# A four-layer gated cross-attention and mixture kernel: feeds taken earlier, another order in two fills, larger pieces in one fill of DRAM, and one layer's router rows made inside its attention

### What does this kernel compute?

```python
x = x + tanh(g_xattn[0]) * L0_xattn(layernorm(x), ctx, ctx)           # softmax
x = x + tanh(g_ffn[0])   * L0_ffn(layernorm(x))                       # top 2 of 8, and a shared expert
x = x + tanh(g_xattn[1]) * L1_xattn(layernorm(x), ctx, ctx, mask)     # linear
x = x + tanh(g_ffn[1])   * L1_ffn(layernorm(x))                       # top 1 of 8
x = x + tanh(g_xattn[2]) * L2_xattn(layernorm(x), ctx, ctx, mask)     # softmax, masked
x = x + tanh(g_ffn[2])   * L2_ffn(layernorm(x))                       # top 1 of 8, with a capacity
x = x + tanh(g_xattn[3]) * L3_xattn(layernorm(x), ctx, ctx, masks)    # softmax, masked
x = x + tanh(g_ffn[3])   * L3_ffn(layernorm(x))                       # dense

def L1_xattn(q, k, v, mask):                                          # linear attention
    qp = relu(heads(layernorm(q @ wq) * gamma + beta)) + 1e-6
    kp = (relu(heads(layernorm(k @ wk) * gamma + beta)) + 1e-6) * mask
    vh = heads(layernorm(v @ wv) * gamma + beta) * mask
    kv = einsum('bhnd,bhne->bhde', kp, vh)
    z  = 1 / (einsum('bhnd,bhd->bhn', qp, kp.sum(-2)) + 1e-6)
    out = einsum('bhnd,bhde,bhn->bhne', qp, kv, z).reshape(b, -1, 128) @ dense_w + dense_b
    return layernorm(out) * gamma + beta

def L1_ffn(x):                                                        # tokens, one expert each
    logits = x @ Wr + br
    expert, p = argmax(softmax(logits)), max(softmax(logits))
    return p * (relu(x @ W1[expert] + b1[expert]) @ W2[expert] + b2[expert])
```

### What does the change do?

Five things are changed. In layers 2 and 3, feeds from the third group on are issued about two rounds earlier, with their fetches. The fills of these layers are reordered: GpSimd's clears come first, the first tile's keys and values are made before its norm, the first four tiles' scales are made by VectorE but for their power, and biases are prepared first. The fill of the expert rows writes consecutive rows from one partition. In layer 1, scales, rows, turns and logits of the router move into the linear attention, and the two stages behind it are left out for that layer. Waits and round numbers are adapted.

```diff
 def two_pass_attention(...):
-    ROWS_FROM = 21
+    ROWS_FROM = 22
 # sync
-                if fed and n % 4 == 0 and 8 <= n:
-                    fetch(n // 4 + 2) if n // 4 + 2 < NB // 4 else None
+                if fed and n % 4 == 2 and 6 <= n < 4 * NBLK - 12:
+                    fetch(n // 4 + 3)
 # vector
+            def first_scales():
+                dve.wait_ge(stats_old, BLOCK)
+                four = slice(0, BLOCK)
+                moments(nc, dve, first_part, 0, core.stats[:, 0:BLOCK * 6], core.mean[:, four], core.var[:, four], ...)
+                nc.vector.tensor_scalar(core.var[:, four], core.var[:, four], EPS, None, ALU.add).then_inc(norm_ready, 1)
                 if fed and b == STEPS[0]:
+                    prepare()
+                    out_bias()
                     place_of_padding()
                     keys_on(0)
                 if fed and there(b + 7):
                     old_stats(b + 7)
+                if fed and b + 7 == BLOCK - 1:
+                    first_scales()
 # gpsimd
+            def first_power():
+                pool.wait_ge(norm_ready, 1)
+                nc.gpsimd.tensor_tensor(core.rstd[:, 0:BLOCK], core.var[:, 0:BLOCK], core.minus_half[:], ALU.pow).then_inc(norm_ready, 1)
+            clear()
             for b in STEPS:
-                if b == -3:
-                    clear()
+                if fed and b == -7:
+                    spread_k(0)
...
-                if there(b - 5) and (b - 5) % 4 == 3 and b - 5 < NB - 1:
-                    new_scales((b - 5) // 4)
-                if fed and there(b + 8) and (b + 8) % 4 == 0:
-                    feed_x((b + 8) // 4)
                 if fed and there(b + 7) and (b + 7) % 4 == 3:
-                    norm_scales((b + 7) // 4)
+                    norm_scales((b + 7) // 4) if b + 7 > 3 else first_power()
+                if there(b - 9) and (b - 9) % 4 == 0 and b - 9 < NB - BLOCK:
+                    new_scales((b - 9) // 4)
+                if fed and b == -8:
+                    feed_x(0)
+                if fed and b == -4:
+                    feed_x(1)
+                if fed and 8 <= b + 10 < NB and (b + 10) % 4 == 0:
+                    feed_x((b + 10) // 4)
 # tensor
             for b in STEPS:
+                if fed and b == STEPS[0]:
+                    mix_bias()
+                    keys_values(0)
 def turned_attention(...):      # the same moves; its feeds:
-                if there(b + 9) and (b + 9) % 4 == 0:
-                    feed_x((b + 9) // 4)
+                if 8 <= b + 11 < NB and (b + 11) % 4 == 0:
+                    feed_x((b + 11) // 4)
 def linear_attention(...):
+    LOGITS, TURNED = [Q[:, 0:BLOCK * E], X[:, 0:BLOCK * E]], [K, V]
 # vector: new_row, last_moments and logits_out as in two_pass_attention
             for t in STEPS:
...
                 if here(t):
                     mix_kv(t)
-            dve.wait_ge(stats_new, ROUNDS)
+                if here(t - 5):
+                    for n in range((t - 5) * B4, (t - 4) * B4):
+                        new_row(n)
+            last_moments()
+            for n in range(NB - 2 * B4, NB - B4):
+                new_row(n)
+            logits_out(0)
+            for n in range(NB - B4, NB):
+                new_row(n)
+            for q in range(1, ROUNDS):
+                logits_out(q)
 # gpsimd: new_scales and last_power as in two_pass_attention
                 if here(t - 2):
                     small_y(t - 2)
+                if here(t - 4):
+                    new_scales(t - 4)
+            last_power()
 # scalar
+            def keep_rows(q):
+                wait(act, rowsT_ready, q + 1)
+                wait(act, logit_ready, q - 1)
+                nc.scalar.activation(L.rowsT[q % 2][:], TURNED[q % 2], ACT.Copy).then_inc(rowsT_out, 1)
+                if t == ROUNDS + 1:
+                    keep_rows(0)
+                    keep_rows(1)
+            for q in range(2, ROUNDS):
+                keep_rows(q)
 # tensor: turn_rows and logits as in two_pass_attention
                 if here(t - 1):
                     attend(t - 1)
+                if t - 2 == ROUNDS - 1:
+                    turn_rows(0)
+                    turn_rows(1)
                 if here(t - 2):
                     finish(t - 2)
...
+            for q in range(2, ROUNDS):
+                logits(q - 2)
+                turn_rows(q)
+            logits(ROUNDS - 2)
+            logits(ROUNDS - 1)
 # fill of the expert rows
-                empties.append((core.rows_in[l][at * P:(at + n) * P, :].rearrange("(t p) d -> p t d", p=P),
+                empties.append((core.rows_in[l][at * P:(at + n) * P, :].rearrange("(p t) d -> p t d", p=P),
 # after the attention
-            if l % 2:
+            if l == 3:
                 norm_scale()
                 norm_and_route(nc, sem, core, ffn[l] if l < 3 else dense[3])
```

More of the change, by code:

```diff
@@ L131, in two_pass_attention @@
     fed = raw is not None
[L132 removed]
+    back_in, x_part, x_fed, stats_old, scale_part, norm_ready, key_part, key_ready, first_part = [sem(f"back_in{k}") for k in range(4)], sem("x_part"), sem("x_fed"), sem("stats_old"), sem("scale_part"), sem("norm_ready"), sem("key_part"), sem("key_ready"), sem("first_part")
     new_part, new_ready, rows_ready, rowsT_ready, rowsT_out, logit_ready, logit_out = sem("new_part"), sem("new_ready"), sem("rows_ready"), sem("rowsT_ready"), sem("rowsT_out"), sem("logit_ready"), sem("logit_out")
@@ L295, in _ @@
                     new_row(2 * (b - ROWS_FROM) + 1)
-                if b == -3:
+                if not fed and b == -3:
                     prepare()
-                if b == -2:
+                if not fed and b == -2:
                     out_bias()
@@ L384, in clear @@
                 last.then_inc(zeroed, 1)
+            def first_power():
+                pool.wait_ge(norm_ready, 1)
+                nc.gpsimd.tensor_tensor(core.rstd[:, 0:BLOCK], core.var[:, 0:BLOCK], core.minus_half[:], ALU.pow).then_inc(norm_ready, 1)
+            clear()
             for b in STEPS:
-                if b == -3:
-                    clear()
-                if there(b + 1):
+                if fed and b == -7:
+                    spread_k(0)
+                if there(b + 1) and (b + 1 > 0 or not fed):
                     spread_k(b + 1)
@@ L411, in keep_k_v @@
                 wait(act, kv_ready, n + 1)
-                if there(n + 1):
+                if there(n + 1) and (n > 0 or not fed):
                     wait(act, xT_ready, n + 2)
@@ L442, in _ @@
                     exponentials(b - 2, 1)
-                if there(b + 1):
+                if fed and b == STEPS[0]:
+                    keep_k_v(0)
+                if there(b + 1) and (b + 1 > 0 or not fed):
                     keep_k_v(b + 1)
@@ L498, in turn_x @@
                 wait(pe, xnT_out, n)
-                wait(pe, v_out, n - 1)
+                wait(pe, v_out, 1 if fed and n == 0 else n - 1)
                 nc.tensor.transpose(proj[:, 384:512], core.xn[n % 2][:], core.ident[:]).then_inc(xT_ready, 1)
@@ L551, in project_out, with mix_bias @@
                 nc.tensor.matmul(O[:, 256:384], core.oT[:], w.wo[:], start=True, stop=True).then_inc(y_ready, 1)
+            def mix_bias():
+                pe.wait_ge(bvb_ready, 1)
+                nc.tensor.matmul(O[:, 256:384], B.bvb[:], w.wo[:], start=True, stop=True).then_inc(bo_mixed, 1)
             for b in STEPS:
+                if fed and b == STEPS[0]:
+                    mix_bias()
+                    keys_values(0)
                 scores(b, 0, b - 2)
-                if there(b + 1):
+                if there(b + 1) and (b + 1 > 0 or not fed):
                     keys_values(b + 1)
+                if fed and b == -1:
+                    queries(0)
                 if there(b + 2):
@@ L562, in _ @@
                     project_out(b - 4)
-                if b == -1:
-                    pe.wait_ge(bvb_ready, 1)
-                    nc.tensor.matmul(O[:, 256:384], B.bvb[:], w.wo[:], start=True, stop=True).then_inc(bo_mixed, 1)
+                if not fed and b == -1:
+                    mix_bias()
                 scores(b, 1, b - 2)
-                if there(b + 1):
+                if there(b + 1) and (b + 1 > 0 or not fed):
                     queries(b + 1)
@@ L590, in turned_attention @@
     x_biased, x_new, stats_new = sem("x_biased"), sem("x_new"), sem("stats_new")
-    back_in, x_part, x_fed, stats_old, scale_part, norm_ready, key_part, key_ready = [sem(f"back_in{k}") for k in range(4)], sem("x_part"), sem("x_fed"), sem("stats_old"), sem("scale_part"), sem("norm_ready"), sem("key_part"), sem("key_ready")
+    back_in, x_part, x_fed, stats_old, scale_part, norm_ready, key_part, key_ready, first_part, kv_first = [sem(f"back_in{k}") for k in range(4)], sem("x_part"), sem("x_fed"), sem("stats_old"), sem("scale_part"), sem("norm_ready"), sem("key_part"), sem("key_ready"), sem("first_part"), sem("kv_first")
     B = core.two
```

(91 more changed lines are left out.)

38 lines of the change are left out of this document (23 added, 15 removed).

### Where does the old version spend its time?

How to read it: one execution, slowest core, us unless ns; L and a number is a source line. 1 busy time by engine, 2 the same in 40 slices (tenths; PEclk the granted TensorE clock), 3 DMA queues, 4 the chain that set the end, 5 groups by cost and what they waited for, 6 DMA issues and landing times. The chain is left out here.

```text
span 1619.2 us, 39934 instructions
## 1 busy us (share of the span) xinstructions
PE 1232.0 (76%) x14170; PEld 1000.4 (62%) x14170; DVE 1007.6 (62%) x2413; ACT 785.2 (48%) x2251; POOL 665.2 (41%) x1017
## 2 busy tenths in 40 slices
PE   4899997865999077650657899996089399999878
PEld 3778886545998066550645777775089266666546
DVE  5678884533665657641446777795056489999733
ACT  1545552323665056520433444442066289999842
POOL 3233430673455036506565644641635534443100
PEclk9999997887999579855887999997599589999989
DMA  7950000112221320001332000000131100000001
GB/s 183 229 100 13 14 4 1 45 50 57 70 69 57 109 93 21 1 1 46 98 110 110 17 23 12 11 4 7 47 123 56 59 23 17 17 12 9 2 14 39
DMA packets 100915, 79.83 MB, mean 49 GB/s; under 512 B 11632, under 2 KB 94576, under 8 KB 99824
## 3 DMA queue, kind: packets, MB, share of 16 engines
q1 hardware_dynamic: 91760, 58.86, 14.2%
q0 software_dynamic: 8960, 18.43, 3.4%
HBM read 46.71 MB, written 30.55 MB: 48 GB/s over the span
## 5 line engine op out<-in xcount | busy, mean ns | idle before, releaser
L408 ACT ACTIVATE big<-bankS 128x1024 f32<-128x1024 f32 x128 | 131.1, 1024 | 218.0 <-PE bankS L482 218.0
L1598 POOL DMA_INDIRECT outputs<-big,places x152 | 146.3, 963 | 160.6 <-DVE big L1631 148.1
L1648 ACT ACTIVATE key_on<-bankS,b 128x128 f32<-128x128 f32 x528 | 152.9, 367 | 85.6 <-PE bankS L1666 85.4
L1611 DVE COPY big<-w_big 128x512 f32 (+1 forms) x152 | 60.7, 400 | 198.1 <-PEq L1528 84.8
L210 DVE TENSOR_REDUCE xnT<-bankS 128x8 f32<-128x1024 f32 x128 | 156.4, 1222 | 32.8 <-PE bankS L475 32.6
L475 PE MATMUL bankS<-kz,two 32*128 32x256 f32 x1024 | 155.1, 422 | 12.7 <-ACT two L437 5.1
L482 PE MATMUL bankS<-two 32*128 32x256 f32 x1024 | 150.3, 409 | 6.2 <-issue 5.1
L786 ACT ACTIVATE big<-big,top 128x128 f32<-128x128 f32 x512 | 152.9, 389 | 4.3 <-DVE top L656 4.3
L1666 PE MATMUL bankS<-key_on,big 128*128 128x128 f32 x1056 | 150.5, 284 | 4.6 <-issue 1.8
L1520 POOL DMA_INDIRECT rows_in<-key_neg,slots x128 | 123.5, 965 | 70.2 <-issue 37.8
L1660 PE MATMUL bankT<-ident,big 128*128 128x128 f32 x152 | 43.1, 288 | 136.8 <-DMA big<-rows_in 136.0
(11 more groups left out here) (333 smaller groups left out, 3209.3 us busy)
## 6 DMA issues: line engine op xcount, KB each, us to landing
big<-rows_in SPq DMA_DIRECT2D x38, 258.0 KB, 2.8
rows_in<-key_neg SPq DMA_DIRECT2D x5, 1548.0 KB, 13.6
ctxT<-in_ctxT SPq DMA_DIRECT2D x96, 64.0 KB, 1.8
w_big<-in_w SPq DMA_DIRECT2D x2, 2304.0 KB, 18.7
big<-outputs SPq DMA_DIRECT2D x8, 512.0 KB, 4.1
back<-outputs SPq DMA_DIRECT2D x16, 256.0 KB, 3.6
w_big<-in_w SPq DMA_DIRECT2D x2, 2048.0 KB, 11.3
outputs<-big,places POOLq DMA_INDIRECT x152
```

Source lines behind the costliest of these rows:

```text
L408: nc.scalar.activation(B.probsT[n % 2][:, pair * 1024:(pair + 1) * 1024], ST[:], ACT.Exp).then_inc(expd, 1)
L1598: nc.gpsimd.indirect_dma_start(core.outputs, bass.IndirectOffsetOnAxis(ap=core.places[:, t:t + 1], axis=0), X.y[:, t % 8 * D:(t % 8 + 1) * ...
L1648: last = nc.scalar.activation(X.hT[t.in8 % 4][:, k * P:(k + 1) * P], S[t.slot][:, k * P:(k + 1) * P], w.act, bias=w.b1[:, bass.ds(e * C + ...
```

### How long did it take before?

| what | before |
| --- | --- |
| median of 3 runs | 1625.47 us (1622.83 to 1626.24) |
| span of the profiled execution | 1619.2 us |
| mean granted TensorE clock | 0.874 |
| busy: TensorE, VectorE, ScalarE, GpSimd | 1232.0, 1007.6, 785.2, 665.2 us |
| 0 to 100 us: share of the DMA engines, TensorE busy | 0.94, 69.82 us |
| 20 to 130 us: TensorE's waits for issue, for a transfer | 5.1 us in 2 waits, 0.5 us in 1 wait |
| 700 to 720 us: TensorE busy, granted clock | 17.10 us, 0.50 |
| 1030 to 1040 us: TensorE, VectorE busy | 10.00, 9.48 us |

### What was expected?

Limits: stretches where one chain of small steps sets the time, and the third layer's full attention rounds. 7 + 12 + 9 + 2 = 30 us, taken as 26 off 1625.5 for overlap: 1599.5 us, range 1588 to 1612.

### Faster or slower?

The kernel now needs 2.7% less time.

The kernel after takes 1579.16 us (median of four runs, 1574.95 to 1581.4) against 1624.15 us before: a ratio of 0.9727, 95% interval 0.969 to 0.9764. It is 45 us faster; 26 us were forecast, and the range ended at 1588 us.

A forecast was written before the change was run, and what follows sets the result against it.

The forecast's parts named there:

- the third layer's rounds: Third layer's attention: TensorE waits 13.9 us in five waits for the divided output; feeding three rounds ahead gains 9 us.
- The larger pieces: Fill of the expert rows, first 100 us: 6 KB pieces against TensorE's 5.1 us of waits for issue; 2 us gained.
- The fills: Starts of third and fourth layer: clears, biases, first keys and values during the fetch; scores 6 us earlier each, sum 12 us.
- The linear attention: Router rows made earlier: tail about 13 us instead of 25.6, rounds and drain 5 to 6 us longer; net 7 us gained.

### Why the forecast fell short

The forecast had the right sign, but the terms of its sum had wrong sizes: 26 us were forecast and 45 us measured.

**The main cause is the third layer's rounds.** Every fourth round, GpSimd made the new norm scales (nine small steps, 3.0 us) and only then the feed (2.3 us) that VectorE needs first in the next round. VectorE waited 22.2 us in five waits, four of them 5.0 us long, and TensorE's granted clock fell to one half behind each of the four. The change put the feeds two rounds ahead and the scales into another round. From first to last divide these rounds took 218.9 us before and 192.4 us after, with TensorE busy for 158 of 158 us in the window from 870 to 1028 us. With the earlier feeds alone they took 196.8 us and the kernel 1596.34 us (ratio 0.9869); with the scales' new place alone 198.0 us and 1599.88 us (ratio 0.9871). Either takes most of the wait away, so their gains don't add up.

**The step that failed is the size of this term.** The forecast took TensorE's own 13.9 us of waits for the divided output and kept 9 us of them, because VectorE is nearly full. It measured 26.5 us. Two things were left out. The round was late by VectorE's wait, 4.4 us in each of four rounds (10.7 against 6.3 us from divide to divide), 18 us; TensorE's whole idle time in these rounds fell from 20.9 to 3.4 us. And the clock at one half made the next rounds 1.5 to 3.0 us longer, 8 us in all. The reason for keeping only 9 us didn't hold either: in that window of the changed kernel VectorE is busy for 141 of 158 us, and TensorE doesn't wait for it. The forecast also laid the wait to a feed begun one round earlier; the trace has the feed behind the scales in GpSimd's order.

**The larger pieces were put at 2 us and are worth more with the rest of the change.** The fill of the expert rows in DRAM now writes up to 24 consecutive rows from one partition: pieces of 12 KB in five transfers and of 8 KB in two more, not the 6 KB and the five transfers that were named, in place of pieces of one row (516 bytes). The execution has 82355 packets instead of 100915. On one chip the whole change took 1580.72 us, and 1589.59 us with the old pieces: 8.9 us. In the trace before, TensorE waited for issue for 5.1 us in the first layer, and in all seven traces with the old pieces it waited so for 2.7 us or more; in none of the four with the larger ones. The first layer's rounds take 198.2 to 201.5 us with these waits and 191.1 to 192.8 us without. The transfers land sooner: 7.3 us instead of 13.6 us at the median of the five. The Trainium skill's page "DMA: Bandwidth & Descriptors", section "Why small descriptors are slow (HBM only)", names a fixed cost per packet and gives 27% for 256 bytes; by its formula 516 bytes would lose about 16%, an estimate, and the measured landing times differ by more. What the waits for issue wait for wasn't tried; nothing the profile shows ends them. With the pieces alone added to the kernel before, the gain was 0.1% (interval from 0.35% faster to 0.16% slower), so their size is open between 2 and 9 us.

**Part of the traces' difference comes and goes.** In the two traces the first divide comes at 56.0 and 47.2 us. This is the clock: the first scores took 2.08 us before and 1.13 us after. A second profile of the same changed kernel had its first divide at 54.5 us, at clock 0.50 from 30 to 40 us. So the change doesn't always bring these 8.8 us. The early clock is in two of four traces with the larger pieces and in none of seven with the old ones; whether the pieces make it likelier isn't shown.

**The fills were put at 12 us, with the first scores 6 us sooner in each of two layers; they gave about 2.** In the third layer the first scores came 2.1 us sooner behind the first fetch (17.5 us instead of 19.6), in the fourth 1.4 us (18.1 instead of 19.5).

In the third layer the clears did move out of the norm's way: before, the norm took 3.43 us beside them, in the changed kernel 0.84 us. The Trainium skill's page "SBUF — State Buffer", section "SBUF: two separate sides", says that the port pair which VectorE and GpSimd share is an exclusive lock, which VectorE takes for an instruction in a two-port mode, or with two inputs in SBUF against a GpSimd instruction that reads SBUF. The trace agrees in that the norm ended at 855.4 us, right behind the last clear at 855.3 us; that the norm is such an instruction isn't shown. But the first norm now stood behind statistics of the fifth tile, which wait for the second feed, and this feed now came after GpSimd's power for the first four scales. With those statistics moved behind the norms the norm started at 10.7 us instead of 13.4, and the first scores came at 15.0 us instead of 17.5. The forecast named this feed as taking some of the gain back.

The rest was lost to the clock, which the forecast left out. Before, TensorE reached the full clock 13.8 us ahead of the first divide of this layer, in the changed kernel 8.9 us ahead. From the first scores to the first divide it took 30.4 us instead of 25.6, and so the first divide came 47.9 us behind the first fetch instead of 45.2. Even with the statistics moved, and the scores 4.6 us sooner than in the kernel before, it came at 45.0 us. All six traces with the reordered fill have these 30 us; four of the five without it have 25.6 to 26.8 us, and the one with the earlier feeds alone 30.3 us. Why the clock rose later wasn't tried.

In the fourth layer the first divide came 37.4 us behind the first fetch instead of 42.4, but the kernel before was slow there: three other traces with the old fill have 39.7 to 39.9 us and one 41.8 us, those with the new one 36.2 to 37.5 us.

**The linear attention was put at 7 us and gave 2.** Its rounds grew by 6.2 us (forecast: 5 to 6 us). The tail fell from 25.6 to 17.2 us, not to 13: the groups of logits fill some 14 us, at 2.45 us each for the most part, and some 3 us pass until VectorE empties the first bank, a wait that the forecast named but gave no time. All of this tail runs at clock 0.50 (686.3 to 703.5 us), as the tail before did; at full clock the same kind of group takes 1.3 us at the end of the third layer. With this part alone in the kernel before the traces give 108.5 to 114.7 us and 25.6 to 17.3 us, and the kernel 1617.17 us (ratio 0.9978, interval 0.994 to 1.0016). Two further traces of kernels with this part have rounds of 112.2 and 112.3 us, so it may be 4 to 5 us.

**Not foreseen at all:** the third layer's drain, from last divide to routing, grew by 3 us (14.4 to 17.3 us; 17.9 us with the scales alone). The clock fell earlier in it: 0.70 over the drain instead of 0.83. All seven traces with the later scales have 17.2 to 17.9 us. Of the four without, three have 14.4 us, and the one with the router's rows moved has 16.8 us, at clock 0.71. So most of the 3 us is the clock, and that the later scales cause it isn't shown.

The terms as measured, 26.5 for the rounds, some 8 for the pieces, 2 for the fills, 2 for the linear attention and 3 lost in the drain, give 36 us; 42 to 45 us were measured. In the two traces above the rest is the 8.8 us ahead of the first divide. In the second trace of the changed kernel it is not: there the linear attention's rounds (112.2 us) and the stretch from the first routing to the linear attention's first transpose (311.7 us instead of 314.2) are shorter. The rest has no one place, and lies within what an execution varies by (the kernel before alone ranged from 1615.32 to 1629.97 us on one chip).

### What carries over to other kernels?

When an engine waits for another one that isn't full, read what stands ahead of the awaited work in that engine's program: moving nine small steps to another round gained as much here as fetching and feeding earlier. Size a stall by the period of the round it sits in, and the rounds behind it, not by the wait of the fullest engine alone. When a chain is started sooner, look at the clock behind it: here scores 2.1 us sooner were followed, at half clock, by a first divide 2.7 us later. Before a difference at a cold start is put down to a change, profile the same kernel twice.

### What did the runs show that was not expected?

- In the third layer's rounds a pause of TensorE of 3.4 us every fourth round was followed by a granted clock of one half (0.60 in the window from 928.0 to 931.5 us); with VectorE's wait cut to 2.1 us the clock was 1.00 from 884 to 1050 us.
- TensorE can be busy for most of a stretch and still run at one half: 9.18 of 10 us at clock 0.50 from 30 to 40 us in one execution, where another execution of the same kernel ran its scores at full speed from 25.5 us on.
- Seven traces with pieces of one row have TensorE waiting 2.7 to 5.1 us for issue on one line in the first 130 us, while the DMA engines are full; four with pieces of 8 and 12 KB have none.
